# A recurrent kernel in which the first of three column groups is folded to 128 PSUM columns

**Profile.** The page is one execution under the profiler, slowest core; times in us unless marked ns, Lnnn a source line. Parts: engine busy times, 40 slices in busy tenths (PEclk is TensorE's granted clock), DMA queues, the critical chain, the costliest instruction groups (busy, mean ns, idle before and its releaser), DMA issues.

```text
span 7751.9 us, 478139 instructions
## 1 busy us (share of the span) xinstructions
PE 5547.4 (72%) x206857; PEld 4361.2 (56%) x206857; DVE 5876.0 (76%) x43694; ACT 2754.9 (36%) x18896; POOL 62.6 (1%) x38
## 2 busy tenths in 40 slices
PE   8866777776667777667777676677766677776666
PEld 4345555555555555555555555555555555555555
DVE  7977777777777777777777777777777777777777
ACT  2123333333333333333333333333333333333333
POOL 0100000000000000000000000000000000000000
PEclk9989999999999999999999999999999999999999
DMA  2000000000000000000000000000000000000000
GB/s 82 0 28 8 9 6 8 9 7 8 9 9 6 9 8 7 8 9 6 8 9 7 9 9 9 6 8 9 7 9 9 9 6 8 9 7 8 9 8 7
DMA packets 83020, 78.19 MB, mean 10 GB/s; under 512 B 69941, under 2 KB 69961, under 8 KB 79689
## 3 DMA queue, kind: packets, MB, share of 16 engines
q1 hardware_dynamic: 80674, 45.63, 2.2%
q10 hardware_dynamic: 40, 0.01, 0.0%
HBM read 19.94 MB, written 8.39 MB: 4 GB/s over the span
## 4 chain that ended last, share of the span: by engine, by line
DVE 52%; PE 44%; issue 3%; DMA 0%; ACT 0%; SPq 0%; DVEq 0%; ACTq 0%
PE ps L702 35%; DVE work L533 21%; DVE pre L537 8%; DVE gc L546 7%; DVE uv L542 5%; PE ps L661 4%; DVE work L561 3%; DVE work L557 2%; PE ps L615 2%; DVE work L550 2%; PE ps L650 1%; DVE pair_a L465 1%; PE ps L670 0%; DMA work<-in_x_dram 0%; DVE work L489 0%
## 5 line engine op out<-in xcount | busy, mean ns | idle before, releaser
L702 PE MATMUL ps<-wh_parts,work 128*32 128x256 f16 (+1 forms) x196608 | 4029.1, 238 | 1961.0 <-DVE work L561 1954.2
L702 PEld LDWEIGHTS ps<-wh_parts,work 128*32 128x32 f16 x196608 | 3565.9, 97 | 2674.1 <-DVE work L561 2541.0
L533 DVE STREAM_TRANSPOSE work<-ps 128x128 f32<-128x128 f32 (+1 forms) x6144 | 1985.1, 349 | 1617.6 <-PE ps L702 1616.9
L374 ACT ACTIVATE gc<-pre 128x6 f32<-128x6 f32 (+1 forms) x6144 | 1252.8, 204 | 4482.2 <-DVE pre L537 4482.2
L382 ACT ACTIVATE tanh_c<-gc 128x2 f32<-128x2 f32 (+1 forms) x6144 | 1219.5, 198 | 103.6 <-DVE gc L546 24.4
L561 DVE SCALAR_TENSOR_TENSOR work<-work 128x2 f16<-128x2 f32 (+1 forms) x6144 | 979.1, 159 | 70.8
L546 DVE SCALAR_TENSOR_TENSOR gc<-uv 128x2 f32<-128x2 f32 (+1 forms) x6144 | 961.7, 157 | 70.8
L557 DVE TENSOR_TENSOR work<-gc,tanh_c 128x2 f32<-128x2 f32 (+1 forms) x6144 | 974.6, 159 | 31.8 <-PE ps L670 24.0
L378 ACT ACTIVATE gc<-pre 128x2 f32<-128x2 f32 (+1 forms) x6144 | 963.0, 188 | 0.0
L550 DVE SCALAR_TENSOR_TENSOR work<-gc,tanh_c 128x2 f16<-128x2 f32 (+1 forms) x6144 | 961.5, 156 | 1.2
L542 DVE SCALAR_TENSOR_TENSOR uv<-gc 128x4 f32<-128x4 f32 (+1 forms) x6144 | 920.6, 150 | 0.0
(11 more groups left out here) (73 smaller groups left out, 840.4 us busy)
## 6 DMA issues: line engine op xcount, KB each, us to landing
work<-xT SPq DMA_DIRECT2D x66, 256.0 KB, 3.0
work<-in_x_dram SPq DMA_DIRECT2D x8, 1024.0 KB, 5.5
out_dram<-work SPq DMA_DIRECT2D x64, 128.0 KB, 2.3
wx_sb<-in_L_cond_Wh_dram SPq DMA_DIRECT2D x1, 4096.0 KB, 14.9
wx_sb<-in_L_cond_Wx_dram SPq DMA_DIRECT2D x4, 1024.0 KB, 4.9
wh_parts<-in_L_cond_W_f_dram SPq DMA_DIRECT2D x1, 1024.0 KB, 5.5
wh_parts<-in_L_cond_W_i_dram SPq DMA_DIRECT2D x1, 1024.0 KB, 7.9
wh_parts<-in_L_cond_W_h_dram SPq DMA_DIRECT2D x1, 1024.0 KB, 10.1
```

Source lines behind the costliest of these rows:

```text
L374: act.activation(gc[:, lo:hi, 0:6], pre[:, lo:hi, 0:6], ACT.Tanh, scale=unscale_half)\
L533: ins = dve.transpose(turned_gates[:, lo * P:lo * P + cols], ps8[:, g, 0:cols])
L702: ins = pe.matmul(ps8[32 * j:32 * j + 32, g, 0:(hi - lo) * P], h_cols[:, k, t % INJECT, :], whm_of[:, k, part, j, lo:hi, :], start=False, ...
```

**Starting point.**

| | before |
|---|---|
| time, median of 3 runs | 7759.68 us (7757.4 to 7765.88) |
| profiled execution, its own time | 7754.1 us |
| span of the profiled execution | 7751.9 us |
| mean granted TensorE clock | 0.99 of full speed |
| PE busy (matmuls) | 5547.4 us, 72% |
| PEld busy (weight loads) | 4361.2 us, 56% |
| DVE busy | 5876.0 us, 76% |
| ACT busy | 2754.9 us, 36% |

**Computes.**

```python
def reference(x, cond_1024, ...):
    x = x + _L0_cond_ref(x, cond_1024, ...)
    x = x + _L1_cond_ref(x, cond_1024, L1_cond_Wx, L1_cond_Wh, L1_cond_b)
    return x

# _L1_cond_ref, x (2, 2048, 512):
xW = jnp.einsum('ntd,dg->ntg', x, Wx) + b
c0 = jnp.zeros_like(h0)
def step(carry, xw_t):
    prev_h, prev_c = carry
    a = xw_t + prev_h @ Wh
    i = sigmoid(a[:, :Hdim]); f = sigmoid(a[:, Hdim:2 * Hdim])
    o = sigmoid(a[:, 2 * Hdim:3 * Hdim]); g = tanh(a[:, 3 * Hdim:])
    next_c = f * prev_c + i * g
    next_h = o * tanh(next_c)
    return ((next_h, next_c), next_h)
```

**Modification.**

`FOLD = (2, 1, 1)` says that the two slices of group 0 now write the same 128 PSUM columns in different rows, each with matmuls of its own, where one matmul of 256 columns did both. The transpose of group 0 has 128 columns. Eight rows of a step's strip are then in use, so the inputs of group 0 enter every 4 steps; those of groups 1 and 2 still enter every 8. The hidden state is kept in two buffers of 64 columns and is placed in its rows by a sliding window of 32 columns. The tiles of the gates are laid out by gate and then slice. The orders of all three engines are new, and the stores of the projected inputs stand in three steps instead of seven.

```diff
-INJECT = 8
...
+FOLD = (2, 1, 1)
...
-STORE_FIRST = GROUP - INJECT
-
-
-PE_ORDER = [(0, 0), (0, 1), (1, 1), (0, 2), (1, 0), (1, 2), (2, 2), (2, 1), (2, 0)]
-DVE_ORDER = [("tr", 0), ("tr", 1), ("sum", 0), ("sum", 1), ("tr", 2), ("mul", 0), ("sum", 2), ("cell", 0),
-             ("mul", 1), ("cell", 1), ("mul", 2), ("h", 0), ("high", 0), ("cell", 2), ("low", 0), ("high", 1),
-             ("h", 1), ("high", 2), ("low", 1), ("h", 2), ("low", 2)]
-ACT_ORDER = [("gates", 0), ("sig", 0), ("gates", 1), ("gates", 2), ("tanh", 0), ("tanh", 1), ("sig", 1),
-             ("sig", 2), ("tanh", 2)]
+STORE_FIRST = GROUP - 4
+H_AT = 32
+
+
+PE_ORDER = [(0, 0), (1, 1), (0, 1), (0, 2), (2, 1), (1, 0), (1, 2), (2, 0), (2, 2)]
+DVE_ORDER = [("tr", 0), ("sum", 0), ("tr", 1), ("mul", 0), ("sum", 1), ("cell", 0), ("tr", 2), ("mul", 1),
+             ("sum", 2), ("cell", 1), ("h", 0), ("high", 0), ("mul", 2), ("low", 0), ("cell", 2), ("high", 1),
+             ("h", 1), ("low", 1), ("high", 2), ("h", 2), ("low", 2)]
+ACT_ORDER = [("gates", 0), ("gates", 1), ("sig", 0), ("tanh", 0), ("sig", 1), ("gates", 2), ("sig", 2),
+             ("tanh", 1), ("tanh", 2)]
...
-        gates_rows = turned_gates.rearrange("p (n r) -> p n r", r=32)
-        h_cols = work[:, 4608:5120].bitcast(F16).rearrange("p (k t c) -> p k t c", k=NK, t=INJECT)
-        pre = sb("pre", [P, NK, GATES * BATCH], F32)
-        gc = sb("gc", [P, NK, (GATES + 1) * BATCH], F32)
-        uv = sb("uv", [P, NK, 2 * BATCH], F32)
+        h_cols = work[:, 4608:4864].bitcast(F16).rearrange("p (k t c) -> p k t c", k=NK, t=2)
+        pre_all = sb("pre_all", [P, NK * GATES * BATCH], F32)
+        gc_all = sb("gc_all", [P, NK * (GATES + 1) * BATCH], F32)
+        uv_all = sb("uv_all", [P, NK * 2 * BATCH], F32)
...
+        def group(g):
+            lo, hi = SLICES[g]
+            n, w = hi - lo, (hi - lo) * BATCH
+            return lo, hi, n, w, gc_all[:, lo * 10:hi * 10], pre_all[:, lo * 8:hi * 8], uv_all[:, lo * 4:hi * 4]
+
+        def row_of(t, g, q):
+            if FOLD[g] == 2:
+                return 8 * (t % 4) + 2 * q
+            return 8 * (t % 8 // 2) + 2 * (t % 2)
+
...
 
-                for r in range(INJECT):
-                    pool.tensor_copy(pick[:, :, 4 * r + b],
-                                     identf[:, b * GROUP + r:(b + 1) * GROUP:INJECT]).then_inc(consts, 1)
+                for f, made in pick.items():
+                    for r in range(8 // f):
+                        row = (8 * r + 2) if f == 2 else 8 * (r // 2) + 2 * (r % 2)
+                        pool.tensor_copy(made[:, :, row + b],
+                                         identf[:, b * GROUP + r:(b + 1) * GROUP:8 // f]).then_inc(consts, 1)
...
-                    row, next_row = t % INJECT, (t + 1) % INJECT
+                    now = (t + 1) % 2
                     for what, g in DVE_ORDER:
-                        lo, hi = SLICES[g]
-                        cols = GATES * NC * (hi - lo)
+                        lo, hi, n, w, gc, pre, uv = group(g)
+                        cols = n * P // FOLD[g]
+                        o = gc[:, 4 * w:5 * w].rearrange("p (k b) -> p k b", b=BATCH)
+                        high = h_cols[:, lo:hi, now, H_AT:H_AT + 2]
                         if what == "tr":
                             wait_gates(dve, t, g)
                             ins = dve.transpose(turned_gates[:, lo * P:lo * P + cols], ps8[:, g, 0:cols])
                         elif what == "sum":
                             wait_dve(dve, t, ("tr", g))
-                            rows = gates_rows[:, lo * GATES:hi * GATES]
-                            ins = dve.tensor_tensor(
-                                pre[:, lo:hi, :].rearrange("p k (g b) -> p (k g) b", b=BATCH),
-                                rows[:, :, 4 * row:4 * row + 2], rows[:, :, 4 * row + 2:4 * row + 4], ALU.add)
+                            rows = turned_gates[:, lo * P:lo * P + cols].rearrange("p (c r) -> p c r", r=32)
+                            if FOLD[g] == 1 and n == 2:
+                                into = pre.rearrange("p (c k b) -> p k c b", k=n, b=BATCH)
+                                rows = rows.rearrange("p (k c) r -> p k c r", k=n)
+                            else:
+                                into = pre.rearrange("p (c r) -> p c r", c=GATES * n // FOLD[g])
+                            row = row_of(t, g, 0)
+                            ins = dve.tensor_tensor(into, rows[..., row:row + 2 * FOLD[g]],
+                                                    rows[..., row + 4:row + 4 + 2 * FOLD[g]], ALU.add)
                         elif what == "mul":
                             wait_act(dve, t, ("gates", g))
-                            ins = dve.scalar_tensor_tensor(uv[:, lo:hi, :], gc[:, lo:hi, 0:4], 1.0, gc[:, lo:hi, 4:8],
-                                                           ALU.add, ALU.mult)
+                            if n == 1 and FOLD[g] == 2:
+                                pairs = gc[:, 0:4 * w].rearrange("p (u v b) -> p u v b", u=2, v=2)
+                                gates, others = pairs[:, :, 0], pairs[:, :, 1]
+                                into = uv.rearrange("p (u b) -> p u b", u=2)
+                            else:
+                                gates, others, into = gc[:, 0:2 * w], gc[:, 2 * w:4 * w], uv
+                            ins = dve.scalar_tensor_tensor(into, gates, 1.0, others, ALU.add, ALU.mult)
                         elif what == "cell":
                             wait_dve(dve, t, ("mul", g))
-                            ins = dve.scalar_tensor_tensor(gc[:, lo:hi, 6:8], uv[:, lo:hi, 2:4], 0.5,
-                                                           uv[:, lo:hi, 0:2], ALU.mult, ALU.add)
+                            ins = dve.scalar_tensor_tensor(gc[:, 3 * w:4 * w], uv[:, w:2 * w], 0.5, uv[:, 0:w],
+                                                           ALU.mult, ALU.add)
                         elif what == "high":
                             wait_act(dve, t, ("sig", g), ("tanh", g))
-                            ins = dve.scalar_tensor_tensor(
-                                h_cols[:, lo:hi, next_row, 4 * next_row:4 * next_row + 2], gc[:, lo:hi, 8:10],
-                                H_SCALE, tanh_c[:, lo:hi, :], ALU.mult, ALU.mult)
+                            ins = dve.scalar_tensor_tensor(high, o, H_SCALE, tanh_c[:, lo:hi, :], ALU.mult, ALU.mult)
                         elif what == "h":
                             wait_act(dve, t, ("sig", g), ("tanh", g))
                             if t == 0:
                                 dve.wait_ge(hist_read, c + 1)
-                            ins = dve.tensor_tensor(hist[:, lo:hi, :, t], gc[:, lo:hi, 8:10], tanh_c[:, lo:hi, :],
-                                                    ALU.mult)
+                            ins = dve.tensor_tensor(hist[:, lo:hi, :, t], o, tanh_c[:, lo:hi, :], ALU.mult)
                         else:
                             wait_dve(dve, t, ("high", g), ("h", g))
-                            ins = dve.scalar_tensor_tensor(
-                                h_cols[:, lo:hi, next_row, 4 * next_row + 2:4 * next_row + 4], hist[:, lo:hi, :, t],
-                                H_SCALE, h_cols[:, lo:hi, next_row, 4 * next_row:4 * next_row + 2],
-                                ALU.mult, ALU.subtract)
+                            ins = dve.scalar_tensor_tensor(h_cols[:, lo:hi, now, H_AT + 4:H_AT + 6],
+                                                           hist[:, lo:hi, :, t], H_SCALE, high,
+                                                           ALU.mult, ALU.subtract)
...
-                for g, (lo, hi) in enumerate(SLICES):
-                    for j in range(NJ):
-                        pe.matmul(ps8[32 * j:32 * j + 32, g, 0:(hi - lo) * P], pick[:, t // INJECT, :],
-                                  xg_of[:, j, lo:hi, :], start=True, stop=False,
-                                  tile_position=(0, 32 * j), skip_group_check=True)
+                for g in range(NG):
+                    f = FOLD[g]
+                    if t % (8 // f) == 0:
+                        for q in range(f):
+                            at = 2 * (f - 1) - 2 * q
+                            for j in range(NJ):
+                                pe.matmul(ps8[32 * j:32 * j + 32, g, 0:cols_of(g)],
+                                          pick[f][:, t // (8 // f), at:at + 32], fold_of(xg_of[:, j], g, q),
+                                          start=(q == 0), stop=False, tile_position=(0, 32 * j), skip_group_check=True)
...
-                    if t % INJECT == 0:
-                        wait_dve(pe, t - 1, *(("tr", g) for g in range(NG)))
+                    if any(t % (8 // f) == 0 for f in FOLD):
+                        wait_dve(pe, t - 1, *(("tr", g) for g in range(NG) if t % (8 // FOLD[g]) == 0))
                         inject(c, t)
...
-                        lo, hi = SLICES[g]
```

(62 more changed lines are left out.)

**Effect.** Change in run time: +11.7%.

| | before | after |
|---|---|---|
| time, median | 7759.68 us (7757.4 to 7765.88) | 8667.65 us (8661.15 to 8671.94) |
| ratio after/before, 95% interval | | 1.1167 (1.1153 to 1.1181) |
| profiled execution: span | 7751.9 us | 8661.7 us |
| mean granted TensorE clock | 0.99 | 0.973 |
| PE matmuls, and as many weight loads | 206857 | 278537 |

A forecast was written before the change was run, and what follows sets the result against it. It took 2,048 closed-loop recurrent steps of 3.46 us as the bound; 0.01 + 0.03 + 0.08, about 0.12 us a step, made some 240 us, less a part for overlap: 7,950 us, range 7,730 to 8,090.

The forecast's parts named there:

- the new orders give back what the shorter transpose saves: Stretch from group 0's transpose to next PE start: mul 0 at 0.80 instead of 1.02 us, yet 2.16 us gains nothing.
- the terms of that sum: Per step: 0.01 + 0.03 + 0.08, about 0.12 us; by 2,048 steps some 240 us.
- the matmuls have the same columns in more instructions: TensorE until group 0 is complete: 72 instructions instead of 40, estimated to cost 0 to 0.05 us a step.
- The chain through VectorE and ScalarE: After group 0's transpose: sum 0 at about 0.35, mul 0 0.80, transpose 2 1.07, mul 2 1.86, next PE start 2.17 us.
- The late end of the hidden state: Low 2 ends about 0.82 us after PE's start, PE wants it at about 0.78: wait near 0.08 us with semaphore.
- The new inputs every 4 steps: Group 0's inputs, entering every 4 steps, fit in PE's idle time.

**Why the prediction was right about the direction and wrong about the size.**

**What the prediction said.** Slower, from 7,760 to 7,950 us (7,730 to 8,090), by 0.12 us a step: the new orders give back what the shorter transpose saves, and the last part of the hidden state comes a little late. The kernel took 8667.65 us. The direction was right, but for the smaller part of the reason: the terms of that sum make some 140 of the 908 us. The size was 908 us instead of 190 to 240, and the range didn't hold it.

**The main cause.** TensorE's instructions don't arrive fast enough. The fold replaces each matmul of 256 columns by two of 128 and lets the inputs of group 0 enter twice as often, so the kernel has 278,537 matmuls instead of 206,857, each with a weight load of its own: 276 TensorE instructions a step instead of 208. They come in blocks of about 256, one packet of the instruction queue (q8) each, and in the three kernels with over 270 instructions a step a block came every 3.69 to 3.71 us on average. At the 3.70 us of the old kernel with one-column matmuls added, 276 instructions need 3.99 us; the mean step of the changed kernel measured 3.98. With 240 a step the blocks came every 3.83 us and 14% of the steps were over 0.1 us late (3% in the kernel before); with 208 to 216 they came every 4.3 to 4.6 us. The number that shows the cause: with the columns kept and 64 instructions fewer a step the changed kernel took 7953.81 us, 714 of the 908 us less. In the other direction, 36 one-column matmuls in idle time, seven steps in eight, made the old kernel 777 us slower with its orders, columns and layouts untouched, and 18 of them only 90 us. In the trace of the changed kernel the stops over 0.3 us between matmuls of one step add up to 720 us, and 95% of them end 1.2 to 1.6 us after a block has landed.

**The step that failed** is the sentence that the matmuls have the same columns in more instructions, and that this costs 0 to 0.05 us a step. Taken over all steps it cost 714 us, 0.35 us a step. The sentence priced matmuls by columns streamed. Columns bore it out where nothing stalled: 72 matmuls took 1.33 us until group 0 was complete, 40 had taken 1.28. But a step that nothing disturbs says nothing of a supply that is used up over many steps. The count could have been set against the instruction queue in the profile before: 1,667 packets of 16 KB in 7751.9 us is one in 4.65 us, and a third more of them at the same time would be one in 3.5. No row of before told the limit, but this supply stood nowhere among the ways in which the time could end elsewhere.

**The chain through VectorE and ScalarE** was read rightly. Reckoned from the start of group 0's transpose: first sum at 0.35, first mul at 0.80, the third transpose at 1.07, its mul at 1.86, the next PE start at 2.17 us. Measured in an undisturbed step of the changed kernel: 0.35, 0.81, 1.09, 1.87, 2.17. The shorter transpose did bring the first mul 0.21 us earlier (1.02 to 0.81), and the new order did spend it, because the transpose of group 2 queues behind the first cell and the hidden state of group 0 behind the last group's mul.

**The late end of the hidden state** was the part of that sum that missed: reckoned at 0.82 us after PE's start with a wait of 0.08 us, measured at 0.76 us. PE's first matmul that reads it started at 0.82 us, about 0.01 us behind the pace of the others, so the wait was nearly nothing. The undisturbed step is 3.52 us and not 3.58; over 3.453 before that is 0.07 us, some 140 us in 2,048 steps.

With the stream relieved and the columns kept the kernel took 7953.81 us, which lies beside the forecast of 7,950. That is in part luck: it is made of these 140 us, of 46 us in the steps in which the loop of 64 begins again and of 30 us in the steps of new inputs, and neither of the last two stood in the sum.

**The new inputs every 4 steps** were said to fit in idle time. With 64 instructions fewer a step and the same columns the steps of 3.65 us come only every eighth (the ones where all groups get inputs), and those between are flat at 3.52: so the additional ones fit as far as time on the engine goes. As instructions they didn't: in the changed kernel the every-eighth step, with 32 such matmuls, has a median of 4.48 us, and one of them ended in a stop of 1.33 us.

**The stops cost twice.** After a stop of 1.33 us the next step ran at a granted clock of 0.50 and its matmuls up to group 0 took 3.07 us, where 1.33 us is usual. Over the span the mean clock fell from 0.99 to 0.973, which is some 310 us more at half clock (twice 0.027 of 8661.7 us less twice 0.010 of 7751.9), and can have cost about half of that, as an estimate. The 714 us hold both, and no run parted them; but with 64 instructions fewer and the columns kept the span had some 210 us at half clock (twice 0.013 of 7952.0) against some 470, so about 130 of the 714 us can be the clock and the rest is mostly the stops. The Trainium skill, "TensorE: Matmul & The Clock Gate", section "Part 1: The HAM clock gate", says that the clock is halved or not by how busy PE has lately been, and the rows agree: PE was busy 0.01 us of 1.30 us and 0.21 of the next 1.30, then the clock was granted at 0.50.

**The orders** are not the cause: with the old ones and the fold the kernel took 8710.06 us. They do make the undisturbed step longer, by 0.04 us with the fold (3.521 to 3.477). The new orders without the fold took 8180.39 us with flat steps of 3.65 us, 0.19 us more than the kernel before; new orders and new layouts weren't parted there. No combination that ran had an undisturbed step below the 3.453 us of the kernel before.

**Why the fetch wasn't hidden.** The Trainium skill, "Runtime: NRT & Kernel Launch", section "Instruction fetch mechanics", says that an engine's sequencer fetches its instructions itself, through a DMA queue of its own, in blocks of 16 KiB with 256 instructions, and that the cost of a block boundary is "mostly hidden", since the sequencer dispatches more slowly than the blocks come. The packets of q8 agree with the blocks (16 KB, about 262 instructions). That the fetch is hidden holds between the matmuls of a step in the kernel before, with a block every 4.36 us in its recurrent part: PE's recurrent matmuls waited 4.9 us on "issue" in 6,000 us. With a block every 3.69 us it is contradicted by 321.8 us of such waits in 6,000, and the measurement decides.

**What stays open** is what the 3.7 us of a block are spent on. A packet of q8 took about 1.1 us in the changed kernel, less than a third of the 3.69 us. From its landing to the end of a stop went 1.41 us (median), and from there to the start of the next packet 1.14 us; that the next block is asked for only when the last one begins to run would fit, but isn't shown, nor is what fills either time. In an undisturbed step PE got through 128 matmuls and their loads, one block's worth, in 2.01 us, so the matmuls themselves are not that limit. That the 3.69 us hold for another program isn't shown either.

**What to carry to other kernels.**

Instructions are a resource with a rate of its own: before a matmul is split into narrower ones, set the instructions of a loop round against the packets of the instruction queue, and ask at what interval they would have to come. A loop can look unchanged step by step, with each engine's share of busy time the same, and still lose time in stops named "issue" (the engine waits for nothing that the profile shows) that move from step to step; the mean step against the undisturbed step shows them. When an experiment takes instructions away, keep the streamed columns, or the clock may move too, as it did here (0.93 instead of 0.99).

**What was not expected of the hardware.**

- TensorE's instructions came at most in one block of 256 every 3.69 to 3.71 us on average in all three kernels that were short of them (14.4 ns an instruction), although the packet itself took about 1.1 us.
- The price has a knee: 240 instructions a step cost 90 us over 208, 272 cost 777 us.
- Less TensorE work lost clock: with 32 matmuls a step left out, PE busy fell to 3867 of 6000 us and the mean granted clock to 0.93; with the same count of instructions and PE busy 4319 us it was 0.99. The first kernel took 8081.08 us, the second 7953.81.
- The step in which the loop of 64 begins again took 7.42 us on average before, 8.64 in the changed kernel and 8.45 with 18 extra matmuls. It doesn't go by the number of instructions in a step: in the two changed kernels with 64 instructions fewer it took 8.78 and 8.92 us, and with the fold off, as many as before, 8.06. What makes it longer, by 38 us over the 31 restarts of the changed kernel, isn't shown.
